# Thirteen subtractions of a quantisation, from GpSimd to VectorE

## The edit

The subtraction of every tile is now done by VectorE, right behind the rounding of that tile. GpSimd keeps the factor additions, the maxima and the bias, in the same order among themselves, and one semaphore counts all sixteen subtractions.

```diff
-Q_DVE = [('c', 2), ('c', 6), ('c', 7)]
...
 VECTOR_ORDER = """
-    floor.c0 round.c0 floor.c1 round.c1 round.c2 floor.c3 less.c2 round.c3 round.c4 floor.c5 round.c5
-    floor.c7 round.c6 round.c7 less.c6 round.x3 less.c7 twos.4 round.x4 add.0 round.x5 twos.5 floor.x6
-    inverse.0 round.x6 add.1 round.x7 add.2 inverse.1 add.3 twos.6 low.0 twos.7 add.4 twos.8 ftop.0
...
+    floor.c0 round.c0 less.c0 floor.c1 round.c1 less.c1 round.c2 less.c2 floor.c3 round.c3 less.c3
+    round.c4 less.c4 floor.c5 round.c5 less.c5 floor.c7 round.c6 less.c6 round.c7 less.c7 round.x3
+    less.x3 twos.4 round.x4 less.x4 add.0 round.x5 less.x5 twos.5 floor.x6 inverse.0 round.x6 less.x6
+    add.1 round.x7 less.x7 add.2 inverse.1 add.3 twos.6 low.0 twos.7 add.4 twos.8 ftop.0 low.1 inverse.2
...
 POOL_ORDER = """
-    less.c0 less.c1 less.c3 less.c4 less.c5 fours.4 less.x3 fours.5 less.x4 fours.6 less.x5 fours.7
-    less.x6 fours.8 less.x7 fmax.0 fours.9 bias.0 fours.10 bias.1 fours.11 bias.2 fours.12 bias.3
-    fours.13 bias.4 fours.14 bias.5 fours.15 bias.6 fmax.1 bias.7
+    fours.4 fours.5 fours.6 fours.7 fours.8 fmax.0 fours.9 bias.0 fours.10 bias.1 fours.11 bias.2
+    fours.12 bias.3 fours.13 bias.4 fours.14 bias.5 fours.15 bias.6 fmax.1 bias.7
...
 def q_done(m):
-    on_dve = QSEQ[m] in Q_DVE
-    n = sum((q in Q_DVE) == on_dve for q in QSEQ[:m + 1])
-    return (q_dve if on_dve else q_pool), n
+    return q_dve, m + 1
...
 # GpSimd
             po.partition_all_reduce(col(XG), col(XTOP), P, RMAX).then_inc(xmax_ready, 1)
-            quantise(0)
             po.wait_ge(ctop_ready, 1)
             po.partition_all_reduce(col(CG), col(CTOP), P, RMAX).then_inc(cmax_ready, 1)
-            for m in range(1, Q_EARLY):
-                quantise(m)
...
 # VectorE
             round_y(0)
+            subtract(0)
             ctx_until(NT)
...
             round_y(1)
+            subtract(1)
             ctx_scale()
...
             round_y(2)
+            subtract(2)
```

More of the change, by code:

```diff
@@ L80 @@
 VECTOR_ORDER = """
-    floor.c0 round.c0 floor.c1 round.c1 round.c2 floor.c3 less.c2 round.c3 round.c4 floor.c5 round.c5
-    floor.c7 round.c6 round.c7 less.c6 round.x3 less.c7 twos.4 round.x4 add.0 round.x5 twos.5 floor.x6
-    inverse.0 round.x6 add.1 round.x7 add.2 inverse.1 add.3 twos.6 low.0 twos.7 add.4 twos.8 ftop.0
[L84 to L88, removed]
+    floor.c0 round.c0 less.c0 floor.c1 round.c1 less.c1 round.c2 less.c2 floor.c3 round.c3 less.c3
+    round.c4 less.c4 floor.c5 round.c5 less.c5 floor.c7 round.c6 less.c6 round.c7 less.c7 round.x3
+    less.x3 twos.4 round.x4 less.x4 add.0 round.x5 less.x5 twos.5 floor.x6 inverse.0 round.x6 less.x6
+    add.1 round.x7 less.x7 add.2 inverse.1 add.3 twos.6 low.0 twos.7 add.4 twos.8 ftop.0 low.1 inverse.2
+    fscale.0 add.5 inverse.3 flow.00 twos.9 flow.01 twos.10 flow.02 low.2 inverse.4 twos.11 result.00
+    add.6 low.3 add.7 inverse.5 result.01 twos.12 low.4 twos.13 inverse.6 twos.14 result.02 result.03
+    low.5 twos.15 inverse.7 ftop.1 result.04 low.6 fscale.1 result.05 flow.10 low.7 flow.11 result.06
+    flow.12 result.07 result.10 result.11 result.12 result.13 result.14 result.15 result.16 result.17
 """
 POOL_ORDER = """
-    less.c0 less.c1 less.c3 less.c4 less.c5 fours.4 less.x3 fours.5 less.x4 fours.6 less.x5 fours.7
-    less.x6 fours.8 less.x7 fmax.0 fours.9 bias.0 fours.10 bias.1 fours.11 bias.2 fours.12 bias.3
-    fours.13 bias.4 fours.14 bias.5 fours.15 bias.6 fmax.1 bias.7
+    fours.4 fours.5 fours.6 fours.7 fours.8 fmax.0 fours.9 bias.0 fours.10 bias.1 fours.11 bias.2
+    fours.12 bias.3 fours.13 bias.4 fours.14 bias.5 fours.15 bias.6 fmax.1 bias.7
 """
@@ L193, in build @@
         y_scaled, d_done, floored, rounded = (sem(n) for n in ("y_scaled", "d_done", "floored", "rounded"))
-        q_dve, q_pool = sem("q_dve"), sem("q_pool")
+        q_dve = sem("q_dve")
         third_done, floor_ready = sem("third_done"), sem("floor_ready")
@@ L358, in _ @@
             add_mask(TB - 1)
-            def quantise(m):
-                po.wait_ge(rounded, m + 1)
-                last_quantised(po, m).then_inc(q_pool, 1)
             def add_ranks(f):
@@ L387, in add_bias @@
                 po.tensor_tensor(xo[:, t, 0:OWN], xo[:, t, 0:OWN], biasb[:, :], ALU.add).then_inc(biased, 1)
-            run_order(POOL_ORDER, {'less': quantise, 'fours': add_ranks, 'fmax': factor_max, 'bias': add_bias})
+            run_order(POOL_ORDER, {'fours': add_ranks, 'fmax': factor_max, 'bias': add_bias})
         def dev_out(s):
```

## What the kernel has to compute

```python
def quant(t):                      # one scale for the whole tensor
    scale = 448.0 / jnp.maximum(jnp.max(jnp.abs(t)), 1e-12)
    q = jnp.clip(t * scale, -448.0, 448.0).astype(jnp.float8_e4m3fn)
    return q.astype(jnp.float32) / scale

# x, ctx: (4, 1024, 1024) f32; factors: (8, 1024, 1024); mask is a bias of (4, 1, 1024)
x = x + jnp.einsum('bmk,bkn->bmn', quant(layernorm(x)), quant(ctx)) + mask
x = x + jnp.einsum('btd,rde->bte', layernorm(x), factors) / math.sqrt(8) + bias
```

## The kernel as it stood

| | before |
|---|---|
| time, median of 3 runs | 277.39 us (276.41 to 278.92) |
| profiled execution, span of its slowest core | 276.8 us (cores: 270.5 to 276.8) |
| VectorE (DVE) busy | 210.4 us, 76% |
| ScalarE (ACT) busy | 141.5 us, 51% |
| TensorE (PE) busy | 121.8 us, 44% |
| GpSimd (POOL) busy | 109.7 us, 40% |
| chain that ended last | DVE 42%, DMA 16%, issue 15%, PE 12%, SPq 7% |

### One profiled run, no edit

The page is one execution under the profiler, slowest core; times in us unless marked ns, Lnnn a source line. Parts: engine busy times, 40 slices in busy tenths (PEclk is TensorE's granted clock), DMA queues, the critical chain, the costliest instruction groups (busy, mean ns, idle before and its releaser), DMA issues.

```text
span 276.8 us, 2208 instructions; the slowest of 8 cores (270.5 to 276.8 us)
## 1 busy us (share of the span) xinstructions
PE 121.8 (44%) x704; PEld 86.8 (31%) x704; DVE 210.4 (76%) x249; ACT 141.5 (51%) x219; POOL 109.7 (40%) x63
## 2 busy tenths in 40 slices
PE   0000234352000000860085296619960659698996
PEld 0000233232000000640021052415430548577885
DVE  0386589986997999464499999999949999865121
ACT  3989399898993220051467715156843055761000
POOL 1000957880000012000988687873059694201000
PEclk9999999999999999995559977968996588999999
DMA  7999999999999999991026444120000970110211
GB/s 238 290 327 244 356 352 331 286 323 352 356 323 326 350 342 347 347 347 39 0 60 245 152 152 152 36 116 0 4 0 14 328 283 21 38 40 19 78 38 57
DMA packets 9514, 53.34 MB, mean 193 GB/s; under 512 B 1056, under 2 KB 3104, under 8 KB 3360
## 3 DMA queue, kind: packets, MB, share of 16 engines
q1 hardware_dynamic: 9504, 53.22, 57.1%
HBM read 51.12 MB, written 2.10 MB: 192 GB/s over the span
## 4 chain that ended last, share of the span: by engine, by line
DVE 42%; DMA 16%; issue 15%; PE 12%; SPq 7%; ACT 3%; POOL 2%; POOLq 1%; ACTq 1%; DVEq 0%
DMA stage<-x_rest 12%; PE ps_f L794 11%; DVE cmx L525 8%; DVE ctxo L571 5%; DMA stage<-c_rest 4%; DVE stage L676 4%; DVE dscr L557 4%; DVE xnT L571 4%; DVE xo L644 3%; SPq L302 3%; SPq L296 3%; DVE sqm L530 2%; DVE stage L678 2%; DVE xnT L661 2%; DVE ctxo L565 2%
## 5 line engine op out<-in xcount | busy, mean ns | idle before, releaser
L719 PE MATMUL ps_t<-ident,nbuf 128*128 128x128 f32 x128 | 25.7, 368 | 63.3 <-POOL nbuf L354 28.9
L794 PE MATMUL ps_f<-f_hi,xnT 128*128 128x256 f16 x256 | 45.3, 280 | 15.8 <-DVE f_lo L698 11.6
L719 PEld LDWEIGHTS ps_t<-ident,nbuf 128*128 128x128 f32 x128 | 21.1, 193 | 67.4 <-issue 64.3
L729 PE MATMUL ps_att<-wq,xqT 128*128 128x512 bf16 x112 | 31.3, 434 | 20.4 <-POOL wq L276 18.1
L530 DVE TENSOR_REDUCE sqm<-ps_att 128x1 f32<-128x1024 f32 x22 | 26.3, 1216 | 14.9 <-ACT ps_att L414 14.9
L794 PE MATMUL ps_f<-f_lo,xnT 128*128 128x256 f16 x128 | 35.8, 280 | 0.0
L276 POOL TENSOR_TENSOR xqT<-dscr,xnT 128x1024 bf16<-128x1024 f32 x8 | 20.1, 2515 | 31.0 <-DVE xnT L571 19.3
L794 PEld LDWEIGHTS ps_f<-f_hi,xnT 128*128 128x128 f16 x256 | 25.8, 101 | 20.5 <-issue 15.3
L739 PE MATMUL ps_f<-f_hi,ident 128*128 128x256 f32 x16 | 6.6, 602 | 45.1 <-DMA f_hi<-fac 45.1
L729 PEld LDWEIGHTS ps_att<-wq,xqT 128*128 128x128 bf16 x112 | 11.9, 109 | 38.2 <-POOL wq L276 19.9
L440 ACT ACTIVATE dscr<-ctxo,sc 128x1024 f32<-128x1024 f32 x6 | 6.8, 1140 | 31.1 <-DVE sc L551 22.0
(11 more groups left out here) (115 smaller groups left out, 337.7 us busy)
## 6 DMA issues: line engine op xcount, KB each, us to landing
stage<-x_rest SPq DMA_DIRECT2D x8, 1024.0 KB, 25.6
stage<-c_rest SPq DMA_DIRECT2D x8, 1024.0 KB, 13.3
stage<-fac SPq DMA_DIRECT2D x8, 1024.0 KB, 10.9
ctxo<-fac SPq DMA_DIRECT2D x6, 1024.0 KB, 5.4
xo<-x_own SPq DMA_DIRECT2D x4, 1024.0 KB, 10.8
ctxo<-c_own SPq DMA_DIRECT2D x4, 1024.0 KB, 28.9
xqT<-x_rest SPq DMA_DIRECT2D x4, 1024.0 KB, 23.8
xqT<-c_rest SPq DMA_DIRECT2D x4, 1024.0 KB, 14.0
```

The costliest lines, as they stand in the source:

```text
L719: last = pe.transpose(dst[:, k * P:(k + 1) * P], src[:, k * P:(k + 1) * P], ident[:, :])
L729: return pe.matmul(product(t)[0][:, h * H:(h + 1) * H], xqT[:, t, k * P:(k + 1) * P], wq[:, k, h * H:(h + 1) * H], start=(k == 0), stop=(k ...
L794: last = pe.matmul(dst, nT[:, t, s, k * P:(k + 1) * P], ff[:, cb, k, :], start=(k == 0 and i == 0), stop=(k == KT - 1 and i == len(parts) ...
```

## On the chip

| | before | after |
|---|---|---|
| time, median of 4 runs | 277.1 us (276.41 to 278.92) | 266.95 us (266.79 to 268.29) |
| span of the slowest core, profiled execution | 276.8 us | 266.5 us |
| mean span of the eight cores, profiled execution | 272.5 us | 262.6 us |

The account below looks back on a forecast made before the run. VectorE was taken to set the pace from 135 us to about 200 us. Wait, contention and added subtractions summed to -7.3 - 19.1 + 14.5 = -11.9 us; the forecast was 265.5 us, range 260.5 to 270.5 us.

Parts of the forecast that it names:

- The wait for the offset ring: Before 135.12 us VectorE idles 7.29 us until GpSimd's subtractions let ScalarE refill the offsets; claimed to go, -7.3 us.
- The contention: Between 134 and 189 us, GpSimd's 15 tensor operations stretch VectorE's by 28.7 us; ten subtractions leave, so -19.1 us.
- One price for all ten, and the additions at theirs: Each GpSimd operation between 134 and 189 us costs VectorE 1.9 us; the five factor additions keep their price.
- The work that is added: Thirteen subtractions come to VectorE at 1.21 us each, x tile 1's fitting into a wait: 12 x 1.21 = 14.5 us.
- the wait for the context maximum: VectorE's idle time into which the subtraction of x tile 1 was claimed to fit, so that it adds nothing.
- All of it at the end: Nearly all of the -11.9 us shows at the end; the last product stretch, from 249.91 us on, moves along.
- small losses where VectorE gets ahead of TensorE: Likely small losses where VectorE gets ahead of TensorE's products; no size given.
- The sum: The wait, contention and added work together: -7.3 - 19.1 + 14.5 = -11.9 us.
- The way to a slower kernel: Early factor additions hold VectorE up through the whole quantisation, saving no contention: -7.3 + 15.7, about 286 us; slower by over 1%: 0.02.

## Looking back

### Why the prediction was right, and where its terms missed

**The main cause.** The change took the kernel from 277.1 to 266.95 us by two separate things on VectorE's path. About six of the ten microseconds, net of the added work, are waits for GpSimd's slow switches between an all-reduce and a tensor operation: with only the subtractions of x tiles 0 to 2 moved, the kernel took 270.56 us against 276.6 us. About four, net of the added work, are contention in the context part, where GpSimd's operations hold VectorE's up: with the five context subtractions moved as well, it took 266.58 us. The last five subtractions, of x tiles 3 to 7, brought nothing that the time shows.

**The wait for the offset ring: right.** The prediction took 7.3 us, from the profiled core, for VectorE's idle time before 135 us, while ScalarE could not refill the ring of offset buffers until GpSimd, slow to return from its second all-reduce, had done the subtractions of x tiles 1 and 2. The wait did vanish, also with only the three early x subtractions moved. Over the eight cores it had been 4.9 to 7.3 us, 6.3 us on average, so the slowest core's number was 1 us high.

**The contention: right, as a total.** It said that GpSimd's tensor operations stretch VectorE's by 1.9 us each, and that 19.1 us would go with ten of them. What VectorE's operations took over their quiet durations, from the first context rounding to the first split of the factors, fell from 28.5 to 10.4 us: 18.1 us. With five idle-buffer additions put on GpSimd in the changed kernel it rose to 20.5 us, and the time to 277.4 us, so the contention is a cause and no by-product. The Trainium skill, "SBUF — State Buffer", section "SBUF: two separate sides", says that VectorE and GpSimd share a port pair under a lock held for the whole instruction, and that VectorE operations with two SBUF inputs or in a two-port mode contend for it. By that rule, the traces agree: the rounding, with two inputs in SBUF, takes 3.37 us beside GpSimd and 1.27 us alone, the addition with one input in PSUM takes 1.28 us beside it, and a rounding that was held ended 1.07 us after GpSimd's subtraction did.

**One price for all ten, and the additions at theirs: wrong, and it did not show in the sum.** 1.9 us is an average. In the rows of the profiled core before, the ten subtractions held VectorE up by 19.0 us, as the prediction had it, but the five of the context part by 2.1 us each and the five of x tiles 3 to 7 by 1.7 us each, since there GpSimd's operations also fall beside additions from PSUM and operations on single columns, which are not held or hold for less. The prediction also let the five factor additions keep their price. They did not: with no subtraction ahead of them they run in the context part and cost 10.4 us instead of 8.8 us. So each subtraction of x tiles 3 to 7 that left GpSimd lowered the total by only 1.3 us, about what it costs VectorE itself. With those five given back to GpSimd the kernel took 266.58 us, ratio 0.9628 against 0.964.

**The work that is added: wrong for the three early tiles.** The prediction counted 12 x 1.21 = 14.5 us, with x tile 1 free because it fits into the wait for the context maximum. That wait was not a fixed one. GpSimd could not start the second all-reduce for 9.3 to 14.5 us after its subtraction of x tile 0, and VectorE idled 5.83 us for it on the profiled core, 3.5 us on the mean core. Without that subtraction the all-reduce starts 0.3 us after the maximum, and VectorE's idle time there is gone. This was a term of the sum that was not seen: with the subtraction of x tile 0 alone moved, the kernel took 273.55 us against 276.6 us. So from the lift of x tile 0 to the rounding of context tile 0, where the prediction had added 2 x 1.21 = 2.4 us, the mean core went from 20.5 to 20.4 us. The row for it stood in the trace of before: GpSimd idle for 14.13 us ahead of a 0.38 us all-reduce, which started 7.5 us after VectorE had issued the maximum that it needed.

**All of it at the end: nearly.** The prediction expected small losses where VectorE gets ahead of TensorE. There is one: 1.3 to 2.1 us, 1.7 us on average, of waiting for a product (near 184 us on the profiled core). From the first split to the end the mean core took 72.5 us instead of 71.8 us; that is inside the spread of the cores (70.9 to 73.9 us before), and no run says what it comes from.

**The sum.** From the first context rounding to the first split: -6.3 (ring) - 18.1 (contention) + 10 x 1.25 (subtractions) + 1.7 (TensorE) = -10.2 us, measured -9.7 us. The prediction's terms for the same part were -7.3 - 19.1 + 12.1 = -14.3 us. Its total of -11.9 us lay only about 2 us from the measured -10 us because the unseen 2.5 us of the early part stood against the oversized 4.6 us of this one (1.0 us at the ring, 1.0 us in the contention, 1.7 us of waiting for TensorE, the rest in the price of a subtraction and in rounding). That it came so near is in part luck.

**The way to a slower kernel did not come.** It had the early factor additions hold VectorE up through the whole quantisation. They do start early and hold it up, for 10.4 us, 1.6 us more than in their old places, but there are five of them wherever they stand.

### What to carry to other kernels

An operation on GpSimd next to VectorE's work costs VectorE its own hold-up, so an offload pays only if what it takes off VectorE is more than what it stretches there; count that by what VectorE runs beside it. Here operations on two SBUF tensors lost 2 us, and so did the floor, which reads one (2.84 us beside GpSimd, 0.69 us alone); the addition from PSUM lost nothing, nor did the reductions (seven in 7.97 us, begun just ahead of the subtraction of x tile 0; four in 4.59 us with GpSimd idle). Look at every all-reduce on GpSimd for tensor operations right before and right after it: a long idle time marked "issue" ahead of an operation whose input has long been ready is a switch, and one tensor operation moved out from between two all-reduces takes two switches away. In the changed kernel such a return is still on the path, 7.20 us behind the first factor maximum, of which VectorE waits for 4.05 us. When a wait on another engine is used as free room for added work, ask first whether the change removes that wait.

### What the runs showed of the hardware that was not expected

GpSimd's switch is slow both ways. Before the change, from its second all-reduce to the next tensor operation it took 9.3 to 11.7 us over the eight cores, with the input ready; from the subtraction of x tile 0 to that all-reduce it took 9.3 to 14.5 us. (The 11.59 us of idle time ahead of that subtraction, equal on seven cores, are no measure of it: there GpSimd started 0.1 us after VectorE's rounding ended.) Two all-reduces with nothing between them: the second started 0.3 us after its input. Later, with the DMA engines nearly idle (share 0.00), the same return took 6.93 us, and the way to the last all-reduce 5.93 us. The slow switches all fell where the DMA engines were busy (share 0.39 to 1.01), but among them the length does not follow the share: the return took 11.67 us at a share of 0.46 on one core and 10.18 us at 0.95 on another. No run varied the transfers alone, so the cause of the difference is open.

The Trainium skill, "GPSIMD Engine Reference", section "2.1 Instruction dispatch", gives about 6 us for the first call of a freshly loaded GpSimd kernel. The quiet return of 6.93 us is near that; the one beside transfers, 11.67 us, is well above it. No run here shows that a loading is what the switch consists of.

An engine can run thirteen more operations and be busy for 4.0 us less, because the busy time of before held 28.5 us in which its operations were held up by another.
